# Where TensorE makes the input-side products of the first two chunks of an expert layer: before or after the gates

### What does this kernel compute?

```python
xf = x.reshape(-1, DIM)
scores = jax.nn.softmax(xf @ gate_w, axis=-1)
weights, indices = jax.lax.top_k(scores, TOP_K)
y = jnp.zeros_like(xf)
for e in range(N_EXPERTS):
    coef = jnp.sum(weights * (indices == e), axis=-1)
    h = jax.nn.silu(xf @ w1[e]) * (xf @ w3[e])
    y = y + coef[:, None] * (h @ w2[e])
z = jax.nn.silu(xf @ ws1) * (xf @ ws3) @ ws2
return (y + z).reshape(shape)
```

### Which lines change?

In the float32 layers (L0, L1 and L3) TensorE makes the input-side products of chunks 0 and 1 (in L0 of its only chunk) directly behind the router's products. The wait for the gates, their transposes, and the gate products of both chunks follow. From chunk 2 on the order is as before, and in L2 too. The router's logits and the turned gates move to the third bank of each half of `psw`, since the first bank now holds products at that time.

```diff
-        logits = psw[:, 0, 0, 0:NT * ER].rearrange("p (t e) -> p t e", t=NT)
-        gps = psw[0:3 * G, 1, 0, 0:TOK // 2].bitcast(BF16)
+        logits = psw[:, 0, 2, 0:NT * ER].rearrange("p (t e) -> p t e", t=NT)
+        gps = psw[0:3 * G, 1, 2, 0:TOK // 2].bitcast(BF16)
...
             last.then_inc(sig["ex_logits"].sem, 1)
-            pe.wait_ge(sig["ex_parts"].sem, sig["ex_parts"].at(1))
-            for t in range(NT):
-                last = pe.transpose(gps[:, t * 128:(t + 1) * 128],
-                                    parts[:, t, :, :].rearrange("p n g -> p (n g)"), core.ident_b[:, :])
-            last.then_inc(sig["ex_gatesT"].sem, 1)
-            pe.wait_ge(sig["ex_consts"].sem, sig["ex_consts"].at(2))
-
-            def hidden(c):
+            def hidden_of(c):
                 loaded(pe, c)
-                if c == 0:
-                    pe.wait_ge(sig["ex_gates"].sem, sig["ex_gates"].at(1))
                 if c >= 2:
                     pe.wait_ge(sig["ex_act"].sem, sig["ex_act"].at(c - 1))
...
+
+            def gates_of(c):
+                if c == 0:
+                    pe.wait_ge(sig["ex_gates"].sem, sig["ex_gates"].at(1))
                 pe.matmul(psw[:, c % 2, 2, 0:B * S], rep[:, c % RING, :], tok(gT[:, :]),
                           start=True, stop=True).then_inc(sig["ex_hidden"].sem, 1)
+
+            if not low:
+                for c in range(min(2, chunks)):
+                    hidden_of(c)
+            pe.wait_ge(sig["ex_parts"].sem, sig["ex_parts"].at(1))
+            for t in range(NT):
+                last = pe.transpose(gps[:, t * 128:(t + 1) * 128],
+                                    parts[:, t, :, :].rearrange("p n g -> p (n g)"), core.ident_b[:, :])
+            last.then_inc(sig["ex_gatesT"].sem, 1)
+            pe.wait_ge(sig["ex_consts"].sem, sig["ex_consts"].at(2))
+
+            for c in range(min(2, chunks)):
+                if low:
+                    hidden_of(c)
+                gates_of(c)
...
-            hidden(0)
             for c in range(chunks):
-                if c + 1 < chunks:
-                    hidden(c + 1)
+                if 2 <= c + 1 < chunks:
+                    hidden_of(c + 1)
+                    gates_of(c + 1)
                 down(c)
```

### What does the profiler show before the change?

One profiled execution on the slowest core, in us unless ns is written; L12 is line 12 of the kernel. 1 busy time (PEld: TensorE's weight loads), 2 busy tenths in 40 slices (PEclk: granted clock), 3 DMA queues, 4 the chain that ended last, 5 costly groups with the idle time before them and its releaser, 6 DMA issues. The chain is left out here.

```text
span 2976.3 us, 40913 instructions
## 1 busy us (share of the span) xinstructions
PE 2484.6 (83%) x15033; PEld 1566.3 (53%) x15033; DVE 1903.1 (64%) x3282; ACT 1328.9 (45%) x1854; POOL 1053.9 (35%) x673
## 2 busy tenths in 40 slices
PE   3455697995799999999999994768899889989779
PEld 1223485773444444444444432347777777767657
DVE  1131335996788888888888834666766756766533
ACT  0010122451077777777777780334444444444311
POOL 0000001662166767767677680121330231132000
PEclk9767798996599999999999996879999999999979
DMA  6313121557633333433334001010000000000012
GB/s 227 110 46 112 64 85 40 178 196 169 96 52 56 56 59 50 67 57 55 59 53 62 29 23 68 12 51 6 18 23 12 10 22 17 10 17 12 29 36 72
DMA packets 199798, 179.70 MB, mean 60 GB/s; under 512 B 109560, under 2 KB 185895, under 8 KB 196302
## 3 DMA queue, kind: packets, MB, share of 16 engines
q1 hardware_dynamic: 199642, 177.61, 25.5%
HBM read 134.58 MB, written 42.42 MB: 59 GB/s over the span
## 5 line engine op out<-in xcount | busy, mean ns | idle before, releaser
L1260 DVE TENSOR_REDUCE qa_rmax<-qa_pa 128x1 f32<-128x500 f32 x1344 | 822.5, 670 | 151.7 <-PE qa_pa L1162 149.6
L1304 ACT ACTIVATE qa_e<-qa_pb,qa_lnb 125x896 f32<-125x896 f32 x768 | 731.5, 1005 | 227.7 <-PE qa_pb L1194 226.6
L1132 POOL CAST qa_r<-qa_e 125x1792 f16<-125x1792 f32 x384 | 646.2, 1687 | 326.1 <-ACT qa_e L1304 324.7
L1162 PE MATMUL qa_pa<-k_operand,q_operand 48*128 48x500 f32 x1536 | 535.4, 456 | 55.3 <-DMA k_operand<-k_dram 31.6
L1162 PEld LDWEIGHTS qa_pa<-k_operand,q_operand 48*128 48x128 f32 x1536 | 257.5, 196 | 360.0 <-DVE qa_rmax L1260 300.4
L1194 PE MATMUL qa_pb<-q_operand,k_operand 50*125 50x448 f32 x1536 | 398.4, 407 | 13.9 <-DMA q_operand<-qa_rowm 9.5
L1206 PE MATMUL qa_pv<-qa_e,qa_ones 125*32 125x448 f32 x3072 | 369.0, 552 | 0.9 <-POOL qa_r L1132 0.9
L1621 PE MATMUL ga_ps<-ga_w,ga_ctp 128*125 128x512 f32 x1152 | 305.3, 412 | 12.1 <-DVE ga_ctp L1748 11.6
L1596 POOL TENSOR_TENSOR ga_rstd<-ga_var,halfneg 125x4 f32<-125x4 f32 x96 | 96.6, 1007 | 607.3 <-DVE ga_var L1802 607.3
L1621 PEld LDWEIGHTS ga_ps<-ga_w,ga_ctp 128*125 128x125 f32 x1152 | 213.0, 192 | 63.8 <-issue 17.2
L156 POOL TENSOR_TENSOR ln_rstd<-ln_ve,halfneg 128x4 f32<-128x4 f32 x8 | 8.1, 1016 | 644.5 <-DVE ln_ve L145 644.5
(11 more groups left out here) (375 smaller groups left out, 3293.6 us busy)
## 6 DMA issues: line engine op xcount, KB each, us to landing
k_operand<-k_dram SPq DMA_DIRECT2D x192, 187.5 KB, 7.0
k_dram<-kv_kT SPq DMA_DIRECT2D x96, 250.0 KB, 3.5
ctxT<-in_ctxT SPq DMA_DIRECT2D x16, 750.0 KB, 14.2
m0cN<-in_ctx SPq DMA_DIRECT2D x8, 1500.0 KB
m1cN<-in_ctx SPq DMA_DIRECT2D x8, 1500.0 KB
v_dram<-kv_kv SPq DMA_DIRECT2D x24, 500.0 KB
qa_vst<-v_dram SPq DMA_DIRECT2D x16, 750.0 KB
ga_ct<-in_ctxT SPq DMA_DIRECT2D x32, 375.0 KB, 3.2
```

Source lines behind the costliest of these rows:

```text
L1132: pool.tensor_copy(r[:, at:at + 4, :], e[:, at:at + 4, :]).then_inc(sem["qa_rounded"], 1)
L1162: last = pe.matmul(pa[:, SLOTS[n % 3], 0:SEG], qop[p:p + PART, hd % QBUF, at:at + 128], kop[p:p + PART, hd % KBUF, u * SEG:(u + 1) * SEG], ...
L1260: dve.tensor_reduce(rmax[:, h // 2 % 2, t, col:col + 1], pa[:, SLOTS[n % 3], 0:SEG], AX.X, ALU.max)\
L1304: act.activation(e[:, at:at + 2, :], pb[0:CH, bank:bank + 2, 0:TQ], ACT.Exp, bias=lnb[0:CH, :])\
```

### How long did it take before?

| what | value |
|---|---|
| time, median of 3 (lowest to highest) | 2980.07 us (2978.57 to 2983.44) |
| the profiled execution's own time, and its span | 2978.41 us, 2976.3 us |
| TensorE busy / VectorE / ScalarE, share of the span | 83% / 64% / 45% |
| expert layer L1, router's products to the last gate product | 324.7 to 470.5 us |
| expert layer L3, the same | 2866.6 to 2965.6 us |
| granted TensorE clock, 317 to 340, 340 to 346, 346 to 352 us | 0.52, 0.56, 1.00 |
| granted TensorE clock, 2858 to 2881, 2881 to 2888, 2888 to 2900 us | 0.56, 0.50, 0.99 |
| TensorE busy, 370 to 474 us | 103.98 of 104.00 us |
| granted TensorE clock, 740 to 820 us (in the quantised attention of layer 4) | 0.50 |

### What happened to the run time?

About level: a run takes 0.33% less time than it did.

| kernel | median (lowest to highest), runs | ratio to the kernel before, 95% interval |
|---|---|---|
| before | 2985.93 us (2977.7 to 2993.69), 20 | |
| after | 2974.64 us (2968.29 to 2985.67), 20 | 0.9967 (0.9955 to 0.9978) |

A forecast was written before the change was run, and what follows sets the result against it. The prediction took VectorE's chain of gate steps as the bound where the change acts, and TensorE from chunk 2 on. Gains of 5.4 us (L1), 5.7 (L3) and 2.5 (L0) sum to 13.6 us: 2966.5 us, range 2961 to 2973.

The forecast's parts named there:

- work moved off the path: TensorE's 11.58 us idle in L1: two sets of products, 9 us, fit there without moving VectorE's chain.
- L0: The layer with one chunk: it loses just its 2.58 us of products, a gain of 2.5 us.
- The exposed path: L1, chunk 0's gate product through silu and two multiplies to `a`: 2.25 us, formerly hidden behind chunk 1's products.
- the price of what follows that path: First down products and chunk 2's products in L1 and L3: no slow-clock cost in the main forecast.
- The likeliest case: L1 gains 7.67 - 2.25 = 5.4 us and L3 5.7 us; with L0's 2.5 us the sum is 13.6 us.
- this case: Clock falls in the roughly 3 us hole before the transposes; L1 and L3 pay 2 us each: gain near 10 us.
- L3's term: L3's first set took 4.82 us, 0.33 us longer than L1's, so a gain of 5.7 us there.
- the prediction's own rule: Gain is the time from first product to `down(0)` less the exposed path: 7.67 - 2.25 us in L1.
- The way to the other side: Quantised attention: its low-clock stretch shifts, 40 us more at half clock cost 20 us or so; slower had chance 0.03.

### Why was the prediction right in its direction and missed its size?

**The main cause of the gain: work moved off the path, right.** The prediction said that in the float32 expert layers TensorE sits idle (11.58 us in L1) while VectorE works out the gates, that the first two chunks' products fit in there, and that nothing in the layer gives the gain back later. All 24 products of L1 ran in 6.78 us and left 5.23 us of that idle stretch, the transposes of the gates still waited for VectorE alone, and from chunk 3 on a set of 12 products takes 2.82 us in both traces. The three changed layers became 10.2 us shorter in sum (18.0 to 15.5, 150.1 to 147.3, 103.3 to 98.4 us), and the timed kernel 9.9 us (0.9967, interval 0.9955 to 0.9978). With the idle stretch filled by matmuls of no use and the products left behind the gates, the kernel took 0.9991 (0.9976 to 1.0007) of the one before, and its three layers were 3.7 us shorter. So it is the place of the products, and not a busier TensorE alone, that brings the gain.

**L0: right.** Forecast 2.5 us for its one chunk, measured 2.5.

**The exposed path: right.** The path from chunk 0's gate product through silu and two multiplies to the down product was put at 2.25 us; from the start of the gate product to that of the down product it took 2.47 us.

**The step that failed: the price of what follows that path.** The likeliest case, 5.4 us in L1 and 5.7 us in L3, took it that the first down product, `down(0)`, and chunk 2's products run as fast as before, so it put the low clock behind the gates at nothing. In L1 the granted clock was 1.00 until about 336 us, fell to 0.50 in the rest of the idle stretch, and came back only at about 346 us. `down(0)` took 3.78 us against 1.99, and chunk 2's products 3.58 us against 2.82. From the start of `down(0)` to chunk 2's gate product it took 6.7 us and not 4.4, so the low clock cost 2.3 us in L1. In L3, with 6.2 us and not 4.4, it cost 1.8 us. That is 4.1 us in sum, and the layers gained 10.2 us and not 13.6. The prediction did name this case, with about 2 us in each of the two layers, a gain near 10 us and 2970 us, but did not make it the likeliest. In that case the size was near: 4 us, against 4.1.

**A smaller slip: L3's term.** The prediction added to L1's 5.4 us only what L3's first set took longer, 0.33 us. These are L3's rows of the kernel before:

```profile
2887.34 0.55 PE L540 MATMUL L3psw<-L3gT,L3rep 51*128 51x448 bf16 x1
2887.82 2.82 PE L538 MATMUL L3psw<-L3hTp,L3wp 128*128 128x448 f32 x12
...
2890.86 1.99 PE L548 MATMUL L3psy<-L3w,L3a 128*128 128x256 f32 x8
```

`down(0)` started 8.27 us after the first product (2890.86 less 2882.59, the start of that product), since the gate product and the second set were slower too (0.55 and 2.82 us, against 0.36 and 2.73 in L1). By the prediction's own rule that makes 6.0 us and not 5.7. L3 gained 4.9 us; some 0.5 us of that came ahead of the transposes (14.1 us and not 14.6 from the router's first product), where the order does not reach.

**That the clock is the cause is shown.** With TensorE kept busy by unused matmuls through the idle stretch, the gap behind the transposes and the wait for the first down product's operand, the clock stayed at 1.00 and `down(0)` took 1.99 us again. L1 took 144.6 us, which is 5.5 us less than before, where 5.4 had been forecast for a full clock. L3 took 96.4 us, 6.9 us less than before where 5.7 had been forecast, and L0 13.5 us. With the first idle stretch alone filled L1 took 146.9 us: the clock held until the gate products and fell at 341 us. So the prediction's picture of the loss, a fall in that stretch, was too narrow: it also fell when TensorE had only thin work from the transposes to the first down product, 0.95 us of 3.3.

The Trainium skill, page "TensorE: Matmul & The Clock Gate", section "What's actually happening", says that "the default state is throttled, and activity releases the throttle". The traces agree: the clock was 0.50 behind the thin stretch with gaps, and 1.00 all through and behind the one that was kept full.

**The time missed its range for a second reason: its base.** The forecast of 2967 us was taken off 2980.07 us, the median of three runs. In 20 runs the same kernel before has a median of 2985.93 us, 5.9 us more, and single runs lie between 2977.7 and 2993.69; a later set of 15 runs gave 2981.71 us. So the level itself moves by some microseconds from set to set. The range ended at 2973 us and the median of the changed kernel is 2974.64 us; 13.6 us off the later median would have been 2972.3 us, still inside. The forecast ratio, 2966.5 / 2980.07 = 0.9954, lies at the edge of the measured interval (0.9955 to 0.9978), whatever the base.

**The way to the other side: not seen.** The low-clock stretch of the quantised attention was feared to grow by 40 us. In the trace of the changed kernel it is 0.50 from 740 to 820 us, as before, and lasts until about 828 us where it ended at about 823 us. The kernel before with its idle stretch filled shows 0.50 still from 828 to 832 us, so a shift by some microseconds doesn't need the new order.

**What stays open.** From the addition to `x` of L1 to that of the attention layer behind it, the two traces of the old order without fillers took 1335.5 and 1333.3 us, and the other six 1340 to 1345 us. The difference arises in the first 370 us or so behind L1; from there on all eight traces keep one pace, to within some 2 us. One of the six (1340.0 us) has the old order, with the idle stretch filled. The two shorter ones come from executions at the fast end of their kernels' runs (2978.41 us, where 20 runs lie between 2977.7 and 2993.69; 2977.69 us, the lowest of its ten), so they may be short by chance. Whether the earlier start is partly given back there is not shown. The 20 timed runs have it in them either way, and their 9.9 us (6.6 to 13.4) agree with the layers' 10.2.

### What carries over to other kernels?

Where TensorE waits for a chain of small VectorE steps whose result it needs only for its last operand, put all products that don't need this result ahead of the wait; the gain is their time less the path that they used to hide. Then price what stands behind the wait at the low clock, unless TensorE is busy up to there: here that took 4.1 us of 13.6. And forecast a small change as a difference or a ratio, for a median of few runs can be further off than the forecast itself: here the base was 5.9 us off, and the sum 3.4 us.

### What did the runs show of the hardware that was not expected?

The granted clock fell without any long pause of TensorE. With the idle stretch of the changed kernel filled by unused matmuls, the gaps around the transposes and the gate products were 0.23, 0.60 and 1.75 us, TensorE worked for 0.95 us of the 3.3 us up to the first down product, and the clock then went from 1.00 to 0.50.

The fall comes late, too: in that run at 341 us, when TensorE had been at work again for some 0.7 us. In the kernel before with its idle stretch filled the clock fell at 341 us in L1, some 0.5 us into the first set of products, behind gaps of 1.22 and 0.72 us. Nearly the same sequence in L3, with gaps of 0.89 and 0.72 us, kept its clock: the first set took 2.64 us there and 4.23 us in L1. So nearly equal work can differ by some 1.6 us from layer to layer. From run to run L2, which the change leaves alone, took 31.5 to 35.0 us.
